# Decoder layer on one core: routing one tile in front with Newton steps for two tiles, and the up matmuls ahead of the next turns

## The chip, the cores and the metric

The kernel runs on one core of a Trainium2 chip. The metric is device time in microseconds (us) of one execution, as the median of several. An execution that is also profiled has a time of its own, and every row below is from that one execution; times in the trace are counted from the start of its span.

## The reference, cut to what matters

The layer is a causal attention, a cross attention and a gated feed-forward network with experts, each after a layer norm and with a residual. All but the last part is left alone. The last part, on 4096 tokens of 256 values:

```python
xt = layernorm(x).reshape(-1, 256)                     # 4096 tokens
scores = sigmoid(xt @ gate_w.T)                        # 16 experts, in 4 groups
...                                                    # keep the 2 best groups, then the 4 best experts
w = w / w.sum(axis=-1, keepdims=True)                  # weights of the 4 chosen
h1 = einsum('td,eid->tei', xt, W1)                     # 176 inner values per expert
h3 = einsum('td,eid->tei', xt, W3)
g = silu(h1) * h3 * combine[:, :, None]
y = einsum('tei,edi->td', g, W2)
z = silu(xt @ Ws1.T) * (xt @ Ws3.T) @ Ws2.T            # shared expert, 352 inner values
x = x + y + z
```

All values are float32. The kernel gets that precision from matmuls on a rounded format by splitting each operand in a high and a low part: high x high, high x low and low x high make one product, so each product is three matmuls.

## The kernel before, in words

The attention parts end about 1350 us into the span. Then `expert_stage` calls three stages, each with five instruction streams (SP for DMA queues, PE for matmuls, ACT, POOL, DVE) that wait for each other by semaphores. The order within a stream is the order in which the code is written; nothing schedules it.

**`route_stage`** goes over 8 tiles of 512 tokens. For each tile: `moments` on DVE (mean, variance, and 13 small steps on 4 columns with the Newton iterations of `rsqrt_steps`), `normalise` on ACT into a `row` buffer (two of them), `turn` on PE (eight 128x128 transposes into `head_ps`), ACT and DVE split them into `xt_hi` and `xt_lo`, `logits` on PE (24 matmuls of 16 columns), an exponential on ACT, `choose` on DVE (scores, the best groups, the best experts, their load, their weights), `places` on PE (prefix sums of the loads), `find_places` on DVE, which ends by writing `slot` (L529), and 16 indirect DMAs on POOL (L438), which send each token's row to the regions of its four experts in `pair_rows`. Between these stands the shared expert, in three pieces per tile: `hidden(u)` (12 matmuls of 512 columns), `tanh`, `gated`, `g_high`, `g_low`, `down(u)` (12 matmuls of 256 columns). The experts' up weights are split piece by piece on ACT and DVE meanwhile. At the stage's start ACT issues one 4 MB DMA that copies x into `sums[0]`; the shared expert's result goes to `sums[1]`.

**`pair_stage`** first loads and splits the down weights (16 pieces through four buffers: SP loads, ACT takes the high part L772, DVE and POOL the low part L835, L809); PE and SP wait for all of it. Then it runs over 144 tiles of 128 chosen rows. A step `s` issues on PE `turn_rows(s)` (2 transposes, L707), `up(s-1)` (6 matmuls of 352 columns, L717), `turn_g(s-2)` (2 transposes, L726) and `down(s-3)` (6 matmuls of 256 columns, L736). In the same step ACT does `high(s)`, `tanh(s-1)`, `g_high(s-2)`, `result(s-3)`, and DVE `low(s)`, `find(s)`, `gated(s-1)`, `g_low(s-2)`. `up(s)` waits for `low(s)` (semaphore `xt_lo_ready4`), which needs `high(s)`, which needs `turn_rows(s)`. POOL adds each result tile into `sums[s % 2]` with an indirect DMA (L815); a send waits until that of two tiles before has landed. The steps stand in a loop of 18 bodies with `UNITS` = 8 steps each. Each body starts by reading words that hold the expert numbers, and PE works out weight addresses in registers from them.

**`combine_stage`** reads both sums (8 tiles of 512 KB each), adds them on DVE (L910), and writes the output.

Of the kernel before, what the change touches and what calls it, by code (L numbers as in the profile page):

```python
# [16 lines left out]
F32 = mybir.dt.float32  # L17
# [35 lines left out]
UNITS = 8  # L53
BODIES = PAIR_TILES // UNITS
LAG = 3
WORD = 6
RING = 4
PAIR_SIGNALS = ("down_hi_done down_lo_done down_lo_done_pool xt_ps_ready xt_hi_ready4 xt_lo_ready4 "
                "pair_ready h_ready4 th_ready4 silu_ready4 g_ready4 gt_ps_ready gt_hi_ready gt_lo_ready y_ps_ready y_ready4 pe_held4 dve_held4 pool_held4 "
                "row_in0 row_in1 row_in2 row_in3 down_in0 down_in1 down_in2 down_in3 pair_sent0 pair_sent1 pair_sent2 pair_sent3").split()  # L60
COMBINE_SIGNALS = "halves_in0 halves_in1 halves_in2 halves_in3 halves_in4 halves_in5 halves_in6 halves_in7 stored5 stored6 out_ready".split()
# [19 lines left out]
ROUTE_F32 = {"token_id": JT, "spare_row": 1, "expert_no": EXPERTS, "region_row": EXPERTS, "group_before": GROUPS * GROUPS, "expert_upto": EXPERTS * EXPERTS, "tile_no": 2, "packed": 2 * 2 * (BODIES + 1)}  # L81
# [10 lines left out]
def expert_stage(nc, const, ident, consts_in, consts, x2, w_experts, out):  # L92


    rows = nc.dram_tensor("pair_rows", (PAD_REGION + P, ROW), F32).ap()
    sums = [nc.dram_tensor(f"sum{i}", (TOKENS + P, D), F32).ap() for i in range(2)]
    with ExitStack() as ctx:
# [5 lines left out]
        tile_words = sb("tile_words", [1, 2 * (BODIES + 1)], I32)  # L103
        with ExitStack() as weights:
            up_hi = weights.enter_context(nc.sbuf_tensor("up_hi", [P, EXPERTS * UP_COLS], F32R))
            up_lo = weights.enter_context(nc.sbuf_tensor("up_lo", [P, EXPERTS * UP_COLS], F32R))
            route_stage(nc, const, ident, consts_in, consts, x2, w_experts, up_hi, up_lo, counts, tile_expert, tile_row, tile_words, rows, sums)
            pair_stage(nc, const, ident, w_experts, up_hi, up_lo, tile_expert, tile_row, tile_words, rows, sums)
# [3 lines left out]
def route_stage(nc, const, ident, consts_in, consts, x2, w_experts, up_hi, up_lo, counts, tile_expert, tile_row, tile_words, rows, sums):  # L112

    with ExitStack() as ctx:
# [5 lines left out]

        ws_hi = sb("ws_hi", [P, SHARED_COLS], F32R)
        ws_lo = sb("ws_lo", [P, SHARED_COLS], F32R)
        gate_hi = sb("gate_hi", [P, KD * EXPERTS], F32R)
        gate_lo = sb("gate_lo", [P, KD * EXPERTS], F32R)
# [5 lines left out]
        x_in = [sb(f"x_in3_{i}", [P, JT, D]) for i in range(2)]  # L130
        z = sb("z", [P, JT, D])
        pad = sb("pad_row", [P, ROW])
        row = [sb(f"row{i}", [P, JT, ROW]) for i in range(2)]
        xt_hi = [sb(f"xt_hi3_{i}", [P, KD, TILE], F32R) for i in range(2)]
        xt_lo = [sb(f"xt_lo3_{i}", [P, KD, TILE], F32R) for i in range(2)]
# [3 lines left out]
        stats = sb("stats3", [P, JT, 6])  # L139
        mean_var = sb("mean_var3", [P, JT, 2])  # L140
        var = sb("var3", [P, JT])
        rstd = sb("rstd3", [P, JT])
        scratch = sb("scratch3", [P, JT])
        shift = sb("shift3", [P, JT])
        e_neg = sb("e_neg", [P, JT * EXPERTS])
        score = sb("score", [P, JT * EXPERTS])
        masked = sb("masked", [P, JT * EXPERTS])
        group_max = sb("group_max", [P, JT * GROUPS])
        greater = sb("greater", [P, JT * GROUPS * GROUPS])
        equal = sb("equal", [P, JT * GROUPS * GROUPS])  # L150
        rank = sb("rank", [P, JT * GROUPS])
        top = sb("top", [P, JT, 8])
        top_at = sb("top_at", [P, JT, 8], U32)
        chosen = sb("chosen", [P, JT * TOP * EXPERTS])
        picked = sb("picked", [P, JT * TOP * EXPERTS])
        placed = sb("placed", [P, JT * TOP * EXPERTS])
        load = sb("load", [P, JT * EXPERTS], BF16)
        tile_load = sb("tile_load", [P, EXPERTS])
        place = sb("place", [P, JT * EXPERTS])
        weight = sb("weight", [P, JT * TOP])  # L160
        weight_sum = sb("weight_sum", [P, JT])
        slot_f = sb("slot_f", [P, JT * TOP])
        slot = [sb(f"slot{i}", [P, JT * TOP], U32) for i in range(2)]
        tiles_i = sb("tiles_i", [P, EXPERTS], I32)
        tiles = sb("tiles", [P, EXPERTS])
        ends = sb("ends", [P, EXPERTS])
# [6 lines left out]
        def bank(name):  # L173
# [9 lines left out]
        LN_STEPS = 3 + 2 + 3 * NEWTON_STEPS  # L183
        names = ("ln_step moments_ready xn_ready tp_ready xt_hi_ready xt_lo_ready logit_ready e_ready route_step load_ready place_ready slot_ready h_ready th_ready silu_ready g_ready "
                 "g_hi_ready g_lo_ready down_done z_ready gate_hi_ready gate_lo_ready w_hi_done shared_lo_done up_lo_done "
                 "w_in0 w_in1 w_in2 x_loaded0 x_loaded1 z_stored x_copied sent0 sent1 counts_zero count_ready pads_ready pad_zero pads_in table_ready table_ps_ready tiles_ready").split()
        S = {n: sem(n + "3") for n in names}
        PIECES = SHARED_CHUNKS + EXPERTS
        block = ctx.enter_context(nc.Block())
# [14 lines left out]
        def _(sp):  # L204
# [15 lines left out]

            load_x(0)
            for n in range(3):
                load_w(n)
            load_x(1)
            for n in range(3, 6):
                load_w(n)
            for t in range(NT):
                if t + 2 < NT:
                    load_x(t + 2)
                for n in range(6 + 2 * t, 8 + 2 * t):  # L230
                    if n < PIECES:
                        load_w(n)
                if t > 0:
                    store_z(t - 1)
            sp.wait_ge(S["pads_ready"], 1)
# [6 lines left out]
            for i in range(2):  # L242
                sp.dma_start(sums[i][TOKENS:TOKENS + P, :], pad[:, 0:D]).then_inc(S["pads_in"], 16)
            store_z(NT - 1)
            sp.wait_ge(S["pads_in"], (EXPERTS + 3) * 16)
            sp.wait_ge(S["z_stored"], NT * 16)
            sp.wait_ge(S["x_copied"], 16)
            for i in range(2):
                sp.wait_ge(S[f"sent{i}"], NT // 2 * JT * TOP * 16)

        @block.tensor
        def _(pe):
            pe.wait_ge(consts_in, consts)

            def turn(t):
                pe.wait_ge(S["xn_ready"], t + 1)
                if t > 0:
                    pe.wait_ge(S["e_ready"], t)
                    pe.wait_ge(S["slot_ready"], t)
                for k in range(KD):  # L260
                    for j in range(JT):
                        mm = pe.transpose(head_ps[k][:, j * P:(j + 1) * P], row[t % 2][:, j, k * P:(k + 1) * P], ident[:])
                    mm.then_inc(S["tp_ready"], 1)

            def logits(t):
                pe.wait_ge(S["xt_lo_ready"], KD * (t + 1))
                if t == 0:
                    pe.wait_ge(S["gate_lo_ready"], 1)
                for j in range(JT):
                    n = 0  # L270
                    for k in range(KD):
                        for xt, gw in ((xt_hi, gate_hi), (xt_hi, gate_lo), (xt_lo, gate_hi)):
                            mm = pe.matmul(head_ps[0][:, j * EXPERTS:(j + 1) * EXPERTS], xt[t % 2][:, k, j * P:(j + 1) * P],
                                           gw[:, k * EXPERTS:(k + 1) * EXPERTS], start=(n == 0), stop=(n == 3 * KD - 1))
                            n += 1
                mm.then_inc(S["logit_ready"], 1)
# [39 lines left out]
            def tile_table():  # L316
# [3 lines left out]
                words = 2 * (BODIES + 1)  # L320
# [1789 lines left out]
```

## Time and profile before

| | us |
|---|---|
| median of the runs shown (2034.58 to 2040.79) | 2038.22 |
| the profiled execution's own time | 2047.06 |
| its span | 2045.2 |
| first and last `slot` of the eight routed tiles | 1391.0, 1605.3 |
| start of `pair_stage`, first up matmul | 1638.59, 1664.03 |
| last down matmul, start of `combine_stage` | 1999.06, 2011.80 |

The median stands 8.84 us under the profiled execution. A row of the timeline reads: start in us, duration in us, engine, line, operation, output <- inputs, number of instructions in the row, and in brackets the engine's idle time before it with what ended it. Only the last 700 us (the three stages) are touched by the change.

### The profile page before, as it was taken

Reading aid. Unit: us, or ns where it says so; the run is one execution under the profiler, and the core shown is the slowest. Engines: PE = TensorE matmul, PEld = TensorE weight load, DVE = VectorE, ACT = ScalarE, POOL = GpSimd, SP = SyncE. Lnnn points to the kernel's source line nnn. Section 1 sums busy time; section 2 is a strip of 40 time slices with the busy share of each in tenths; the row PEclk is TensorE's granted clock in tenths of the full one; section 3 lists DMA queues with packets and bytes.
Section 4 is the critical chain, followed back from the end, with each engine's and each line's share of the span. In section 5 each row is a group of like instructions: output and inputs, shape, how many; then the busy total and the mean of one; then the engine's idle time right before and its main releaser. Section 6 shows DMA issues by size and latency. Waiting matters only on the chain. (4 is left out here: it accounts for less than half of the span.)

```text
span 2045.2 us, 51133 instructions
## 1 busy us (share of the span) xinstructions
PE 1644.0 (80%) x15230; PEld 1308.0 (64%) x15294; DVE 1460.6 (71%) x5379; ACT 1118.0 (55%) x3148; POOL 1123.0 (55%) x1701
## 2 busy tenths in 40 slices
PE   6688888888789858888888888837787649999990
PEld 4576766767667745555555555526666549998990
DVE  2679898888988847777777777717656447777772
ACT  2576766666667626666666767622232245555550
POOL 0556656566566525666666666624454436666661
PEclk9899999999999968999999999957777769999995
DMA  6100001101000010000000000042333447777767
GB/s 171 41 12 12 32 12 44 32 12 33 30 25 22 22 50 17 29 31 31 31 27 25 31 31 31 26 162 91 121 131 121 150 113 115 117 114 117 115 107 264
DMA packets 104847, 137.74 MB, mean 67 GB/s; under 512 B 12432, under 2 KB 91152, under 8 KB 104432
## 3 DMA queue, kind: packets, MB, share of 16 engines
q1 hardware_dynamic: 74496, 85.16, 13.9%
q0 software_dynamic: 28416, 40.46, 10.8%
q10 hardware_dynamic: 1808, 10.49, 1.3%
q8 instruction: 73, 1.20, 0.2%
q14 instruction: 54, 0.44, 0.1%
HBM read 76.28 MB, written 63.98 MB: 69 GB/s over the span
## 5 line engine op out<-in xcount | busy, mean ns | idle before, releaser
L1951 POOL TENSOR_SCALAR_AFFINE_SELECT probs<-probs 128x254 f32<-128x254 f32 (+1 forms) x1024 | 326.2, 355 | 235.8 <-ACT probs L1909 233.5
L2017 DVE CUSTOM_DVE_ANT_0 banded<-s_q,band_sb 128x192 f32<-128x192 f32 x1024 | 304.7, 353 | 127.4 <-PE s_q L1795 127.3
L815 POOL DMA_INDIRECT sum<-ring,pair_at x144 | 224.6, 1560 | 124.4 <-issue 55.9
L1447 ACT ACTIVATE prob<-s_ps,shift 128x64 f32<-128x64 f32 x512 | 153.0, 325 | 205.8 <-DVE shift L1541 205.8
L1909 ACT ACTIVATE probs<-s_k 128x384 f32<-128x384 f32 x512 | 223.1, 488 | 67.5 <-PE s_k L1800 59.1
L438 POOL DMA_INDIRECT pair_rows<-row,slot x128 | 126.6, 989 | 126.5 <-DVE slot L529 89.8
L1466 POOL TENSOR_TENSOR prob_n<-prob,row_sum 128x512 f32<-128x512 f32 x64 | 69.1, 1080 | 206.9 <-DVE row_sum L1546 206.9
L1795 PE MATMUL s_q<-qk 32*128 32x192 f32 x1024 | 123.5, 318 | 67.4 <-DVE q L2023 49.2
L1795 PEld LDWEIGHTS s_q<-qk 32*128 32x128 f32 x1024 | 80.4, 190 | 137.9 <-DVE row_max L2017 84.6
L1373 PE MATMUL u_ps<-prob_t,kv_tok 64*64 64x64 f32 x2048 | 89.7, 228 | 64.9 <-issue 37.8
L1905 ACT ACTIVATE qk<-qk_ps,one_row_sb 128x512 fp32r<-128x512 f32 x128 | 88.0, 688 | 94.1 <-PE qk_ps L1757 93.7
L1373 PEld LDWEIGHTS u_ps<-prob_t,kv_tok 64*64 64x64 f32 x2048 | 73.2, 138 | 86.3 <-issue 84.0
L1800 PE MATMUL s_k<-q,qk 32*128 32x192 f32 x1024 | 123.5, 320 | 0.6 <-DVE q L2023 0.6
L1473 POOL TENSOR_TENSOR q_cos<-q_raw,cos 128x512 f32<-128x512 f32 x64 | 82.5, 1290 | 73.4 <-ACT q_raw L1438 71.4
L1822 PE MATMUL ot_ps<-probs,v_ext 128*32 128x192 f32 x2048 | 115.5, 345 | 1.7 <-POOL probs L1951 1.3
L1535 DVE TENSOR_TENSOR q_both<-q_cos,q_turn 64x512 f32<-64x512 f32 x128 | 110.9, 866 | 6.9 <-POOL q_turn L1478 1.8
L1447 ACT ACTIVATION_READ_ACCUMULATOR prob<-s_ps,shift 128x1 f32 x512 | 111.1, 217 | 0.0
L717 PE MATMUL h_ps<-up_hi,xt_hi 128*128 x288 | 107.1, 372 | 4.2 <-issue 1.8
L1478 POOL TENSOR_TENSOR q_turn<-q_turn,sin 128x512 f32<-128x512 f32 x64 | 81.8, 1277 | 42.6 <-DVE q_turn L1525 42.6
L717 PE MATMUL h_ps<-up_lo,xt_hi 128*128 x288 | 93.8, 326 | 0.0
L717 PE MATMUL h_ps<-up_hi,xt_lo 128*128 x288 | 93.8, 326 | 0.0
L736 PE MATMUL y_ps<-down_hi,gt_hi 88*128 x288 | 93.1, 323 | 0.3 <-issue 0.3
(273 smaller groups left out, 5455.8 us busy)
## 6 DMA issues: line engine op xcount, KB each, us to landing
ring<-pair_rows SPq DMA_DIRECT2D x144, 132.5 KB
x_in<-x SPq DMA_DIRECT2D x16, 512.0 KB, 4.8
w_stage<-w_experts SPq DMA_DIRECT2D x16, 352.0 KB, 3.3
x_res<-x SPq DMA_DIRECT2D x8, 512.0 KB, 3.8
x<-x_sb SPq DMA_DIRECT2D x8, 512.0 KB, 2.9
xn<-xn_sb SPq DMA_DIRECT2D x8, 512.0 KB, 2.9
res<-x SPq DMA_DIRECT2D x32, 128.0 KB, 2.0
enc<-ctx_in SPq DMA_DIRECT2D x32, 128.0 KB, 2.4
```

What stands on the lines that cost most here:

```text
L438: pool.indirect_dma_start(rows, bass.IndirectOffsetOnAxis(ap=slot[s % 2][:, j * TOP + k:j * TOP + k + 1], axis=0), row[s % 2][:, j, :], No ...
L717: mm = pe.matmul(h_ps[u % 2][:, 0:2 * INNER], xt[u % 2][:, k * P:(k + 1) * P], w[:, bass.ds(e * UP_COLS + k * 2 * INNER, 2 * INNER)], star ...
L815: pool.indirect_dma_start(sums[u % 2], bass.IndirectOffsetOnAxis(ap=pair_at[:, u % UNITS:u % UNITS + 1], axis=0), y[u % RING], None, compu ...
L1373: mm = pe.matmul(u_ps[64 * h:64 * h + 64, (2 * bp + b) * POS:(2 * bp + b + 1) * POS], kv_tok[i][r, bp * KV_RANK:(bp + 1) * KV_RANK], prob_ ...
L1447: last = act.activation(prob[u % 2][:, c], s_ps[:, c], ACT.Exp, scale=ATT_SCALE, bias=shift[u % 2][:, b:b + 1], accum_out=row_sum[u % 2][: ...
L1535: dve.tensor_tensor(dst[r, h, :], c_out[r, :], turned[u % 2][r, :], ALU.add).then_inc(S[name + "_ready"], 1)
L1795: mm = pe.matmul(s_ps[k][:, at], q0[u % 4][r, rows], kt[u % 4][r, cols], start=True, stop=True, skip_group_check=True)
L1800: mm = pe.matmul(st_ps[k][:, at], kt[v % 4][r, rows], q1[v % 2][r, cols], start=True, stop=True, skip_group_check=True)
L1822: mm = pe.matmul(ot_ps[h * HEAD_ROWS:(h + 1) * HEAD_ROWS, cols], v_ext[b][:, n, hh * QUAD_HEADS + h, :], probs[u % 2][:, h, n * WINDOW:(n ...
L1909: act.activation(probs[u % 2][:, h, :], st_ps[h % 2][:, 0:2 * WINDOW], ACT.Exp, scale=X_SCALE).then_inc(S["prob_ready"], 1)
L1951: last = pool.affine_select(part, part, [[0, 2], [step, count]], ALU.is_ge, zero, base=least, channel_multiplier=-step)
L2017: last = dve.tensor_tensor_reduce(banded[h % 2][:, c], s_ps[h % 2][:, c], mask_in[:, c], scale=1.0, scalar=MASKED, op0=ALU.add, op1=ALU.ma ...
```

## The change

Routing: the routing of tile `r = s + 1` is woven between the pieces of the shared expert of tile `s`, with its slots found in the same iteration; before, they were found in the next. The 24 logits matmuls of 16 columns become 6 of 512 columns, followed by an exponential on 16x512 and four small transposes back (`turn_e`). The Newton steps leave `moments` and become `scales`, done for two tiles at a time (five calls for eight tiles). There are three `row` buffers. The copy of x and the zeros of a third sum are issued by SP tile by tile, behind the first loads. `normalise(0)` stands in front of the splits of the shared weights. The down weights are loaded at the end of `route_stage`, into `raw_down`.

Tiles of chosen rows: bodies of 12 steps instead of 8, `up(s-1)` ahead of `turn_rows(s)`, three sums instead of two (a send waits for that of three tiles before), all low parts of the down weights on DVE, and PE's wait for them only at the first `down`. `combine_stage` adds three sums. The core of the diff:

```diff
-UNITS = 8
+UNITS = 12
+SUMS = 3
+ROWS = 3
...
             load_x(0)
             for n in range(3):
                 load_w(n)
             load_x(1)
+            load_x(2)
             for n in range(3, 6):
                 load_w(n)
             for t in range(NT):
...
+                start_sums(t)
...
+            sp.wait_ge(S["h_ready"], SHARED_CHUNKS * (NT - 1))
+            sp.wait_ge(S["xn_ready"], NT)
+            sp.wait_ge(S["route_step"], NT * ROUTE_STEPS)
+            for t in (NT - 3, NT - 2):
+                sp.wait_ge(S[f"sent{t % ROWS}"], (t // ROWS + 1) * JT * TOP * 16)
+            down_src = w_experts[0:HALF, SHARED_COLS + EXPERTS * UP_COLS:]
+            for n in range(4):
+                part = slice(n * 4 * DOWN_COLS, (n + 1) * 4 * DOWN_COLS)
+                sp.dma_start(raw_down[:, part], down_src[:, part]).then_inc(S["down_raw_in"], 16)
...
             turn(0)
             logits(0)
+            turn_e(0)
+            hidden(0)
+            places(0)
             for s in range(NT):
-                u = SHARED_CHUNKS * s
-                hidden(u)
-                places(s)
+                u, r = SHARED_CHUNKS * s, s + 1
                 if s > 0:
-                    down(u - 2)
+                    hidden(u)
+                if r < NT:
+                    turn(r)
...
+                if s > 0:
                     down(u - 1)
                 hidden(u + 1)
...
-                hidden(u + 2)
-                if s + 1 < NT:
-                    turn(s + 1)
+                if r < NT:
+                    logits(r)
                 down(u)
-                if s + 1 < NT:
-                    logits(s + 1)
+                if r < NT:
+                    turn_e(r)
...
+                hidden(u + 2)
+                down(u + 1)
+                if r < NT:
+                    places(r)
...
-            act.dma_start(sums[0][0:TOKENS, :], x2).then_inc(S["x_copied"], 16)
             act.wait_ge(consts_in, consts)
             act.activation(gate_hi[:], gate[:], ACT.Copy).then_inc(S["gate_hi_ready"], 1)
+            normalise(0)
             for n in range(SHARED_CHUNKS):
                 split(n)
-            normalise(0)
...
                 for s in range(count):
+                    if begin <= s - UP < end:
+                        up(wait, base, s - UP, expert(s - UP))
                     if begin <= s < end:
                         turn_rows(wait, base, s)
-                    if begin <= s - UP < end:
-                        up(wait, base, s - UP, expert(s - UP))
...
-                ring_wait(pool, sent, base, u - 2)
+                ring_wait(pool, sent, base, u - SUMS)
...
-                dve.wait_ge(S[f"halves_in{t}"], 32)
+                dve.wait_ge(S[f"halves_in{t}"], 16 * SUMS)
+                dve.tensor_tensor(halves[1][t][:], halves[1][t][:], halves[2][t][:], ALU.add).then_inc(S["two_added"], 1)
+                dve.wait_ge(S["two_added"], t + 1)
                 dve.tensor_tensor(halves[0][t][:], halves[0][t][:], halves[1][t][:], ALU.add).then_inc(S["out_ready"], 1)
```

`gap`, `spacer` and the new order of the buffers only fix where `raw_down` lies, so that it shares memory with buffers that are done by then.

**PE in the loop over tiles of chosen rows, before** (`xt_ps` is the turn of the next rows, `h_ps` the up product, `gt_ps` the turn of the gated values, `y_ps` the down product; REGISTER_ALU and ISA rows are address work of PE's sequencer):

```order
L736 MATMUL y_ps<-down_hi,gt_lo 128x256
L707 MATMUL xt_ps<-ident,ring 128x128 x2
L658 REGISTER_ALU
L717 REGISTER_ALU x2
L717 ISA
L717 MATMUL h_ps<-up_hi,xt_hi_0 128x352
L717 REGISTER_ALU
L717 MATMUL h_ps<-up_lo,xt_hi_0 128x352
L717 MATMUL h_ps<-up_hi,xt_lo_0 128x352
```

**The same place of the changed kernel:**

```order
L806 MATMUL y_ps<-down_hi,gt_lo 128x256
L734 REGISTER_ALU
L785 REGISTER_ALU x2
L785 ISA
L785 MATMUL h_ps<-up_hi,xt_hi_0 128x352
L785 REGISTER_ALU
L785 MATMUL h_ps<-up_lo,xt_hi_0 128x352
L785 MATMUL h_ps<-up_hi,xt_lo_0 128x352
```

and, where that `up` ends, the turns follow:

```order
L785 MATMUL h_ps<-up_hi,xt_lo_0 128x352
L775 MATMUL xt_ps<-ident,ring 128x128 x2
L794 MATMUL gt_ps<-ident,g_1 88x128 x2
L806 REGISTER_ALU x2
L806 ISA
L806 MATMUL y_ps<-down_hi,gt_hi 128x256
```

The pair of transposes moved from ahead of the six up matmuls to behind them. The rows that an `up` multiplies were turned, before, a whole step ahead of it; now only the two `turn_g` transposes and the six down matmuls stand between their turn and their use.

**DVE in a tile of the routing, before** (`e_neg` to `rank` order the groups, `xt_lo` is the low part of the turned tile, `slot` the rows' destinations):

```order
L540 TENSOR_TENSOR g_lo<-g,g_hi 128x512
L468 TENSOR_TENSOR xt_lo_1<-head_ps,xt_hi_1 128x512 x2
L477 TENSOR_SCALAR e_neg<-e_neg 128x64
L478 RECIPROCAL score<-e_neg 128x64
L479 TENSOR_REDUCE group_max<-score 128x16
L485 TENSOR_TENSOR greater<-group_max 128x64
```

**and of the changed kernel:**

```order
L592 CAST slot<-slot_f 128x16
L597 SCALAR_TENSOR_TENSOR g<-g,h_ps 128x512
L599 SCALAR_TENSOR_TENSOR g<-g,h_ps 128x512
L524 TENSOR_TENSOR xt_lo_0<-head_ps,xt_hi_0 128x512 x2
L603 TENSOR_TENSOR g_lo<-g,g_hi 128x512 x2
L608 TENSOR_TENSOR up_lo<-w_stage,up_hi 128x704 x2
L597 SCALAR_TENSOR_TENSOR g<-g,h_ps 128x512
L599 SCALAR_TENSOR_TENSOR g<-g,h_ps 128x512
L506 BN_STATS stats<-x_in_0 128x6 x3
L507 BN_STATS stats<-x_in_0 128x6
L509 BN_AGGR mean_var<-stats 128x2 x3
L510 BN_AGGR mean_var<-stats 128x2
```

Before, the low parts of a tile's turn were followed at once by the long run of small routing steps; now two `g_lo`, two weight splits, a gated piece and the next moments stand between them.

## Rows read from the trace of the kernel before

**Rows 1.** Windows, busy us and (instructions) of each engine, granted clock, DMA share, GB/s.

```profile
1400.00:1500.00 100.00, 76.67 (x371) 66.61 (x370) 62.75 (x217) 27.80 (x50) 55.50 (x57) 0.76 0.36 125
1800.00:1900.00 100.00, 95.89 (x700) 91.17 (x699) 73.92 (x304) 55.46 (x176) 67.58 (x44) 1.00 0.71 115
2012.00:2045.00 33.00, 0.00 (x0) 0.00 (x0) 9.80 (x8) 0.00 (x0) 0.00 (x0) 0.50 0.96 381
```

**Rows 2.** Source line L529, the last step of a tile's routing on DVE.

```profile
L529 DVE CAST slot<-slot_f x8: 174/174/175, 1391.0 to 1605.3; 128x16 uint32<-128x16 f32 x8
```

**Rows 3.** Waits from 1400 to 1600: who waited for whom, us, times, longest.

```profile
POOL pair_rows L438 <- DVE slot L529: 60.7, 6, 10.9
...
PE y_ps L311 <- DVE g_lo L540: 24.5, 6, 4.3
```

**Rows 4.** Timeline of POOL in the routing, one send of 16.

```profile
1484.01 0.97 POOL L438 DMA_INDIRECT pair_rows<-row,slot  x1 [0.32 <-issue]
```

**Rows 5.** Timeline of the routing's start, DVE and ACT.

```profile
1355.69 0.17 DVE L461 TENSOR_SCALAR var<-mean_var 128x4 f32<-128x4 f32 x1
...
1358.07 0.16 DVE L463 SCALAR_TENSOR_TENSOR shift<-mean_var,rstd 128x4 f32<-128x4 f32 x1
...
1366.89 0.84 ACT L380 ACTIVATE ws_hi<-w_stage 128x768 fp32r<-128x768 f32 x1 [16.36 <-DMA w_stage<-w_experts]
...
1370.48 2.06 ACT L387 ACTIVATE row<-x_in,shift,rstd 128x256 f32<-128x256 f32 x4
```

**Rows 6.** Timeline at the start of the tiles of chosen rows.

```profile
1638.59 17.07 SPq L689 DMA_DIRECT2D ring<-w_experts  x16
1641.37 2.74 ACT L772 ACTIVATE down_hi<-ring 88x512 fp32r<-88x512 f32 x4 [7.80 <-DMA ring<-w_experts]
...
1663.02 0.42 DVE L839 TENSOR_TENSOR xt_lo<-xt_ps,xt_hi 128x256 fp32r<-128x256 f32 x1 [3.52 <-ACT xt_hi L776]
...
1664.03 0.66 PE L717 MATMUL h_ps<-up_hi,xt_hi 128*128 x1 [0.85 <-DVE xt_lo L839]
```

**Rows 7.** Timeline of one step of that loop.

```profile
1800.48 0.38 PE L707 MATMUL xt_ps<-ident,ring 128*128 128x128 f32 x2
...
1800.62 0.41 PE L717 MATMUL h_ps<-up_hi,xt_hi 128*128 x1
...
1800.96 0.38 ACT L776 ACTIVATE xt_hi<-xt_ps 128x256 fp32r<-128x256 f32 x1
...
1801.37 0.42 DVE L839 TENSOR_TENSOR xt_lo<-xt_ps,xt_hi 128x256 fp32r<-128x256 f32 x1
...
1801.68 0.38 PE L726 MATMUL gt_ps<-ident,g 128*88 128x128 f32 x2
```

**Rows 8.** Timeline of PE where one body ends and the next begins.

```profile
1806.86 0.38 PE L707 MATMUL xt_ps<-ident,ring 128*128 128x128 f32 x2
...
1809.63 0.43 PE L707 MATMUL xt_ps<-ident,ring 128*128 128x128 f32 x2 [0.49 <-issue]
```

**Rows 9.** Timeline of the loop's last two tiles.

```profile
1996.31 0.40 DVE L857 SCALAR_TENSOR_TENSOR g<-g,pair,h_ps 128x176 f32<-128x176 f32 x1
...
1996.62 0.41 DVE L861 TENSOR_TENSOR gt_lo<-gt_ps,gt_hi 88x256 fp32r<-88x256 f32 x1
...
1996.76 0.42 PE L726 MATMUL gt_ps<-ident,g 128*88 128x128 f32 x2 [0.40 <-DVE g L857]
...
1997.52 0.38 PE L736 MATMUL y_ps<-down_hi,gt_hi 88*128 x1 [0.34 <-issue]
```

**Rows 10.** Timeline from the last down matmul to the last addition.

```profile
1999.06 0.28 PE L736 MATMUL y_ps<-down_hi,gt_lo 88*128 x1
...
2006.42 1.56 POOL L815 DMA_INDIRECT sum<-ring,pair_at  x1 [0.67 <-issue]
2011.80 4.28 SPq L891 DMA_DIRECT2D half<-sum  x8
...
2035.04 1.23 DVE L910 TENSOR_TENSOR half<-half 128x1024 f32<-128x1024 f32 x1 [1.50 <-DMA half<-sum]
```

More of the change, by code:

```diff
@@ L95, in expert_stage @@
     rows = nc.dram_tensor("pair_rows", (PAD_REGION + P, ROW), F32).ap()
-    sums = [nc.dram_tensor(f"sum{i}", (TOKENS + P, D), F32).ap() for i in range(2)]
+    sums = [nc.dram_tensor(f"sum{i}", (TOKENS + P, D), F32).ap() for i in range(SUMS)]
     with ExitStack() as ctx:
@@ new lines, in route_stage @@
+        xt_hi = [sb("xt_hi3_0", [P, KD, TILE], F32R)]
+        xt_lo = [sb("xt_lo3_0", [P, KD, TILE], F32R)]
+        row = {i: sb(f"row{i}", [P, JT, ROW]) for i in ((NT - 2) % ROWS, (NT - 3) % ROWS)}
+        e_exp = sb("e_exp", [EXPERTS, TILE])
+        chosen = sb("chosen", [P, JT * TOP * EXPERTS])
+        placed = sb("placed", [P, JT * TOP * EXPERTS])
+        picked = sb("picked", [P, JT * TOP * EXPERTS])
+        greater = sb("greater", [P, JT * GROUPS * GROUPS])
+        equal = sb("equal", [P, JT * GROUPS * GROUPS])
@@ new lines, in route_stage @@
+        weight_sum = sb("weight_sum", [P, JT])
+        slot_f = sb("slot_f", [P, JT * TOP])
+        stats = sb("stats3", [P, JT, 6])
+        spacer = sb("spacer", [P, 6 * EXPERTS])
+        reach = sb("reach", [P, EXPERTS * EXPERTS])
+        tiles_i = sb("tiles_i", [P, EXPERTS], I32)
+        tiles = sb("tiles", [P, EXPERTS])
+        ends = sb("ends", [P, EXPERTS])
+        z = sb("z", [P, JT, D])
+        row[(NT - 1) % ROWS] = sb("row_last", [P, JT, ROW])
+        xt_hi.append(sb("xt_hi3_1", [P, KD, TILE], F32R))
@@ L138, in route_stage @@
         g_lo = [sb(f"g_lo{i}", [P, TILE], F32R) for i in range(2)]
[L139 to L166, printed above, removed]
+        slot = [sb(f"slot{i}", [P, JT * TOP], U32) for i in range(ROWS)]
         behind = sb("behind", [P, 2 * EXPERTS])
@@ L268, in logits, with turn_e @@
                     pe.wait_ge(S["gate_lo_ready"], 1)
-                for j in range(JT):
[L270 to L276, printed above, removed]
+                n = 0
+                for k in range(KD):
+                    for xt, gw in ((xt_hi, gate_hi), (xt_hi, gate_lo), (xt_lo, gate_hi)):
+                        mm = pe.matmul(head_ps[0][0:EXPERTS, :], gw[:, k * EXPERTS:(k + 1) * EXPERTS], xt[t % 2][:, k, :], start=(n == 0), stop=(n == 3 * KD - 1))
+                        n += 1
+                mm.then_inc(S["logit_ready"], 1)
+            def turn_e(t):
+                pe.wait_ge(S["e_ready"], t + 1)
+                for j in range(JT):
+                    mm = pe.transpose(head_ps[0][:, j * EXPERTS:(j + 1) * EXPERTS], e_exp[:, j * P:(j + 1) * P], ident[0:EXPERTS, 0:EXPERTS])
+                mm.then_inc(S["e_turned"], 1)
             def places(t):
@@ L623, in pair_stage @@
         y = [ring[:, RING * ROW + i * D:RING * ROW + (i + 1) * D] for i in range(RING)]
-        stage = [ring[0:HALF, i * DOWN_COLS:(i + 1) * DOWN_COLS] for i in range(4)]
         xt_hi = [sb(f"xt_hi4_{i}", [P, KD * P], F32R) for i in range(2)]
@@ L880, in sb @@
             return ctx.enter_context(nc.sbuf_tensor(name, shape, dt))
-        halves = [[sb(f"half{i}_{n}", [P, JT, D]) for n in range(NT)] for i in range(2)]
+        halves = [[sb(f"half{i}_{n}", [P, JT, D]) for n in range(NT)] for i in range(SUMS)]
         S = {n: ctx.enter_context(nc.semaphore(n)) for n in COMBINE_SIGNALS}
```

272 lines of the change are left out of this document (160 added, 112 removed).

## The prediction, made before the changed kernel ran

> **What bounds the kernel now.** I read the windows first, since the change touches three stages with different limits. In the routing (one window of 100 us shown, the next one alike) PE is busy 76.67 us, at a mean granted clock of 0.76, DVE 62.75 and POOL 55.50: no engine is full [rows 1]. In the loop over chosen rows PE is busy 95.89 of 100 at a clock of 1.00, the others at most 74: there PE is the bound [rows 1]. The end is DMA, 381 GB/s with a share of 0.96 [rows 1].
>
> The line that writes the slots gives the routing's period: (1605.3 − 1391.0) / 7 = 30.6 us per tile [rows 2]. Who ends that period? The waits from 1400 to 1600 say that POOL waits 60.7 us for slots and PE 24.5 us for the shared expert's low parts, both for DVE [rows 3]; DVE works only 0.63 × 30.6 = 19.2 us per tile. So it is a chain through the engines, in which DVE does the long run of small routing steps while PE stands behind it. POOL's own floor is 16 × (0.97 + 0.32) = 20.6 us per tile [rows 4]. PE's work is 0.767 × 30.6 = 23.5 us per tile at the clock it was granted.
>
> In the loop I read one step: from the turns at 1800.48 to those three steps later at 1806.86 is 3 × 2.127 us [rows 7, 8]. PE's matmuls follow without a gap, because the rows that `up` needs were turned a whole step earlier.
>
> **The change, part by part.**
>
> *Start of the routing.* ACT had the normalised rows' scales at 1358.07 + 0.16 but stood before the weights' splits, which waited for a load until 1366.89; it began the first `normalise` at 1370.48 [rows 5]. Now `normalise` goes first and the 4 MB copy is issued in pieces behind the loads: 1370.48 − 1358.23 = 12.2. I take **−12**. Bounds: 0, if the first `hidden` waits for the weights as late as now, and −16, if the shorter logits add to it.
>
> *Seven periods of the routing.* The logits, the exponential, the turns back and the routing steps now lie between the pieces of the tile in front, and the g_low that PE waits for no longer stands behind the routing steps. The period can't fall under POOL's 20.6, and stays at 30.6 if the chain is only put in another order. PE's 23.5 is the nearest row, since it is what is left when the waits go; I add 1.7, under half of the 24.5 / 6.5 tiles = 3.8 us that PE waits for g_low per tile now, for hand-offs that remain: 25.2. 7 × (25.2 − 30.6) = **−38**; bounds −70 and 0. The Newton steps take 1358.23 − 1355.69 = 2.5 us a call [rows 5]; five calls instead of eight take 7.6 us off DVE, which isn't the bound there, so I give them nothing beyond the period. Nor is the third row buffer priced: it lets `normalise` run ahead of POOL. The weights' tail after the last slot (33 us to 1638.59) loses a last `down` or so: **−2**, bounds −10 and +10, the latter if the 2.9 MB of down weights that SP now loads there, behind two tiles' sends, land late.
>
> *Start of the pair stage.* It begins at 1638.59 and the first `up` at 1664.03: 25.4 us [rows 6]. Now the 16 high parts wait for no load: ACT's first four took 2.74, so 16 take 10.9 [rows 6]; DVE follows with 16 low parts, and a turn's high part, low part and hand-off take some 2.5 more: 13.4. **−12**; bounds −8 and −15. POOL's five low parts are gone, and DVE's 16 hide behind ACT's 16.
>
> *The loop: the turns behind the up matmuls.* This term decides. After `turn_rows(s)` PE has only `turn_g` and `down` left, and then `up(s)`, which needs these very rows. The chain from one `up` to the next is: six up matmuls until the next instruction starts, 1801.68 − 1800.62 = 1.06; from the turns' start to ACT's high part, 1800.96 − 1800.48 = 0.48; to DVE's low part, 1801.37 − 1800.96 = 0.41; that low part, 0.42 [rows 7]; and the hand-off back to PE. Up to there it is 2.37, more than the 2.127 of today. The hand-off has two kinds of row. From the end of a gated value (1996.31 + 0.40) to its turn at 1996.76 it is 0.05. From the end of a low part (1996.62 + 0.41) to the down matmuls at 1997.52 it is 0.49, with the releaser "issue": matmuls whose weight address PE's sequencer works out in registers behind the semaphore [rows 9]. The first `up` of the stage is of that kind as well: 1664.03 − 1663.44 = 0.59, at half the clock [rows 6]. The changed order has the same REGISTER_ALU and ISA rows between the wait and the first up matmul, so I take 0.49: a step of **2.86 us**. Today this delay is paid ahead of time, since the wait is long over when the sequencer comes to it. 144 × (2.86 − 2.127) = +106; bounds 0.05 and 0.59, so +42 and +120.
>
> By the Trainium skill, Perfetto Trace Analysis, section Sequencer-only Instruction (DRAIN, etc), the sequencer waits for its semaphores, executes, and only then fetches the next instruction. The rows with 0.49 and 0.59 agree with it; by it the register work can't be done while the low part is awaited. Against it, the Trainium skill, TensorE: Matmul & The Clock Gate, section Step-by-step: what each phase is for, has PE pull weight loads ahead of matmuls in flight; if that covered the delay, it would be rival A below.
>
> Other loops don't bind: DVE is busy 0.74 × 2.127 = 1.6 us a step, and POOL sends in 1.56 plus an idle 0.3.
>
> *Bodies of 12.* From 1664.03 to the last down at 1999.06 are 335 us; 144 × 2.127 = 306 leave 29. Three steps of filling and draining are 6.4, so a boundary between bodies costs (29 − 6.4) / 17 = 1.3; the step at one of them takes 1809.63 − 1806.86 = 2.77, and the ones behind it are slow as well [rows 8]. Six boundaries go: −8. At the eleven left, reading a third word adds work, but PE already stands idle 0.7 us a step, which hides about half: −8. Together **−16**; bounds −8 and −22. Loop in all **+90**.
>
> *Third sum.* After the last down at 1999.06, four more sends run, the last from 2006.42, to 2011.80 [rows 10]: they were behind. With a slower step and no wait for the send of two tiles before, POOL has caught up, and one send and its landing remain: **−6**, bounds −8 and 0. In the combination 4.2 MB more are read: at 381 GB/s [rows 1] that is +11; the added 1.23 us addition per tile [rows 10] lies under the loads. **+11**, bounds +8 and +15.
>
> **Sum:** −12 − 38 − 2 − 12 + 90 − 6 + 11 = **+33**. The profiled execution (2047.06, span 2045.2) would become 2080; the runs' median of 2038.22 stands 8.8 under it and becomes 2071.
>
> **The rivals.**
>
> *A, faster: the hand-off is hidden.* If the sequencer has done the address work before the wait ends, the hand-off is 0.05 and the step 2.42: 144 × 0.293 − 16 = +26 for the loop, and −33 in all: **2005**. For it: the weight addresses don't depend on the awaited data. Against it: both rows of such a matmul behind a fresh wait. It decides at a hand-off of 0.28; under that the change is faster. 0.18.
>
> *B: PE's order doesn't stall at all*, the step stays at 2.127 because some other work covers the chain, and only six boundaries are saved: −8 instead of +90, so 1971. Against it: 2.37 us of chain before any hand-off. 0.04.
>
> *C: the routing falls to POOL's floor*, 20.6 a tile: −32 more, 2039, no change. For it: PE's 23.5 is at a clock of 0.76, and matmuls that aren't interrupted are granted more. Against it: every piece still passes PE, ACT and DVE in turn. 0.12.
>
> *D: the routing doesn't gain*, because the interleaved pieces keep PE waiting and its clock low: +38, 2109. 0.07.
>
> **How the numbers follow.** The forecast has 0.59, its own range 2030 (POOL near its floor) to 2098 (0.59 of hand-off, a period of 27). About 0.3%, 6 us, is what a measurement can tell from no change. Faster: A, B, a third of C and a little of the forecast, 0.28. Same: the rest of C and the forecast's lower end, 0.11. Slower: the forecast and D, 0.61. The range reaches to A and up to the forecast's upper end: 2002 to 2100, leaving out B, D and the tails.
>
> **What would show it.** In the loop: starts of the turns 2.86 us apart (2.42 in A), PE busy some 72 of 100 us, an idle time of about 0.7 in front of the first up matmul of a step, ended by DVE's `xt_lo` or by issue. In the routing: `slot` eight times, 25 us apart, the first near 1379. The first `up` about 13 us after the stage begins; POOL's last send right behind the last down; a combination of about 40 us. The prediction is wrong if the steps stay near 2.1, or if PE works on at 95 of 100 in the loop.

## The result, and the profile after

The changed kernel takes 2065.06 us (median of 4 runs, 2061.72 to 2067.65) against 2036.4 us of the kernel before (4 runs, 2027.59 to 2040.79). The ratio is 1.0145 with a 95% interval of [1.0107, 1.0183]: slower by 22 to 37 us, a little over 1%. The forecast was 2071, slower.

The profiled execution has a span of 2059.8 us, 14.6 over that of before. The attention parts, which the change doesn't touch, ended 18.4 us earlier in it (the first instruction of the routing at 1331.2, not 1349.6); in the profiles of the experiments below that point lies between 1333 and 1340, at 1333 also in a kernel that differs from the one before in the order of two statements of the loop over chosen rows alone. So it is taken for scatter from one execution to another, and it is left out when the three changed stages are taken by themselves: 2059.8 − 1331.2 = 728.6 us against 695.6, **+33.0**. The prediction wrote +33 for its sum too, but its terms add up to +31, so that the forecast should have read 2069; the slip of 2 us changes nothing in what follows. By its terms:

| stretch | before | after | difference | forecast |
|---|---|---|---|---|
| routing's start to the first slot | 41.4 | 26.8 | −14.6 | −12 |
| first slot to the last | 214.3 | 176.6 | −37.7 | −38 |
| last slot to the pair stage | 33.3 | 41.7 | **+8.4** | −2 |
| pair stage to the first up matmul | 25.4 | 14.1 | −11.3 | −12 |
| first up to the last down matmul | 335.0 | 417.3 | **+82.3** | +90 |
| last down to the combination | 12.7 | 8.3 | −4.4 | −6 |
| combination to the end | 33.4 | 43.7 | +10.3 | +11 |

The windows of the changed kernel (busy us of each engine, granted clock, DMA share, GB/s) answer to [rows 1]:

```profile
1357.00:1457.00 100.00, 70.89 (x372) 55.96 (x373) 75.07 (x265) 39.61 (x67) 64.10 (x64) 0.86 0.59 190
1800.00:1900.00 100.00, 83.38 (x562) 75.45 (x561) 56.60 (x250) 44.01 (x142) 54.53 (x35) 1.00 0.58 93
```

In the routing PE is busy 71 us of 100 instead of 77, but at a clock of 0.86 instead of 0.76, and DVE has risen from 63 to 75. In the loop PE has fallen from 96 to 83. The same view from the first slot to the last, seven tiles, before and after:

```profile
1391.00:1605.30 214.30, 159.09 (x758) 136.23 (x756) 140.66 (x496) 61.09 (x111) 110.67 (x112) 0.77 0.35 119
1358.00:1534.60 176.60, 130.49 (x674) 102.94 (x674) 128.54 (x440) 67.09 (x112) 111.88 (x112) 0.86 0.59 191
```

PE works 18.6 us a tile instead of 22.7, and stands idle 6.6 instead of 7.9. What it waits for most, after the change:

```profile
PE y_ps L352 <- DVE g_lo L603: 21.2, 13, 3.1
PE head_ps L323 <- DVE counts L571: 16.9, 7, 3.9
```

`counts` holds how many rows each expert has got so far; PE needs it for `places`. The line of the slots, which answers to [rows 2]:

```profile
L592 DVE CAST slot<-slot_f x8: 174/174/176, 1358.0 to 1534.6; 128x16 uint32<-128x16 f32 x8
```

(1534.6 − 1358.0) / 7 = 25.2 us per tile instead of 30.6. One step of the loop, in order of time, answers to [rows 7]:

```profile
1800.69 0.42 PE L785 MATMUL h_ps<-up_hi,xt_hi 128*128 x1 [0.47 <-DVE xt_lo L902]
...
1801.76 0.38 PE L775 MATMUL xt_ps<-ident,ring 128*128 128x128 f32 x2
...
1802.18 0.38 ACT L843 ACTIVATE xt_hi<-xt_ps 128x256 fp32r<-128x256 f32 x1 [1.45 <-PE xt_ps L775]
...
1802.60 0.42 DVE L902 TENSOR_TENSOR xt_lo<-xt_ps,xt_hi 128x256 fp32r<-128x256 f32 x1 [1.09 <-ACT xt_hi L843]
...
1803.50 0.42 PE L785 MATMUL h_ps<-up_hi,xt_hi 128*128 x1 [0.44 <-DVE xt_lo L902]
...
1804.57 0.38 PE L775 MATMUL xt_ps<-ident,ring 128*128 128x128 f32 x2
```

From up to up it is 2.81 us. What was added up before can be read off here: 1801.76 − 1800.69 = 1.07 for the six up matmuls, 0.42 to the high part, 0.42 to the low part, 0.42 for it, which ends at 1803.02, and 0.48 until the next up matmul at 1803.50. The waits in the loop from 1700 to 1900 name the two that PE stands in front of, its weight load and the matmul:

```profile
PEld h_ps L785 <- issue: 47.0, 70, 1.3
PE h_ps L785 <- DVE xt_lo L902: 27.3, 65, 0.5
```

PE stands in front of `up` in 70 steps, 47 us in all for its weight loads: 0.67 a step. The end of the routing and the start of the pair stage, which answers to [rows 6], on SP:

```profile
1540.68 2.39 SPq L269 DMA_DIRECT2D raw_down<-w_experts  x4
1544.42 20.76 SPq L275 DMA_DIRECT2D pair_rows<-pad_row  x16
...
1567.43 0.44 SPq L235 DMA_DIRECT2D sum<-z  x1
```

and on ACT and PE:

```profile
1562.53 1.02 ACT L444 ACTIVATE z<-y_ps 128x1024 f32<-128x1024 f32 x1 [3.75 <-PE y_ps L352]
...
1576.33 8.42 ACT L839 ACTIVATE down_hi<-raw_down 88x512 fp32r<-88x512 f32 x16 [12.78 <-PEq L121]
...
1590.38 0.66 PE L785 MATMUL h_ps<-up_hi,xt_hi 128*128 x1 [10.25 <-DVE xt_lo L902]
```

The 16 padding transfers take 20.76 us to issue behind the four loads of the down weights, and the last tile's z (its shared expert's result, 512 KB into a sum) follows only at 1567.43; the pair stage begins at 1576.3. What ends the routing is this store of z: in every profile here the pair stage begins 0.4 to 0.9 us after it has landed. Its rows before, and its row among the DMA issues before and after (queue, count, KB each, us to landing):

```profile
1632.54 1.02 ACT L394 ACTIVATE z<-y_ps 128x1024 f32<-128x1024 f32 x1 [12.39 <-PE y_ps L311]
...
1634.11 0.45 SPq L219 DMA_DIRECT2D sum<-z  x1
```

```profile
sum<-z SPq DMA_DIRECT2D x1, 512.0 KB, 4.0
```

```profile
sum<-z SPq DMA_DIRECT2D x1, 512.0 KB, 8.4
```

From the last slot to the end of ACT's z it is 29.0 us instead of 28.3; from there to SP's issue 3.9 instead of 0.5; to landing 8.4 instead of 4.0. The differences, 0.7 + 3.3 + 4.4, are the whole growth of this stretch. The end of the loop, which answers to [rows 10]:

```profile
2007.74 0.28 PE L806 MATMUL y_ps<-down_hi,gt_lo 88*128 x1
...
2010.27 1.56 POOL L877 DMA_INDIRECT sum<-ring,pair_at  x1 [0.30 <-issue]
2016.05 0.33 SPq L954 DMA_DIRECT2D half<-sum  x1
```

POOL's last send starts 2.5 us behind the last down matmul; before, it was 7.4.

### The profile page after: what moved, and what is told of

The parts are those of the page before. It is cut to its first block and busy times, and to the rows that moved or that the text cites. A ratio compares the mean times of both kernels' runs of the same rounds, so it can differ in the third digit from the quotient of the medians.

```text
span 2059.8 us, 50796 instructions
## 1 busy us (share of the span) xinstructions
PE 1612.6 (78%) x15118; PEld 1262.8 (61%) x15182; DVE 1454.0 (71%) x5353; ACT 1115.3 (54%) x3148; POOL 1115.9 (54%) x1696
## 5 line engine op out<-in xcount | busy, mean ns | idle before, releaser
L843 ACT ACTIVATE xt_hi<-xt_ps 128x256 fp32r<-128x256 f32 x144 | 55.1, 383 | 227.9 <-PE xt_ps L775 227.9
L902 DVE TENSOR_TENSOR xt_lo<-xt_ps,xt_hi 128x256 fp32r<-128x256 f32 x144 | 61.2, 425 | 163.3 <-ACT xt_hi L843 163.3
L785 PEld LDWEIGHTS h_ps<-up_hi,xt_hi 128*128 128x128 f32 x288 | 54.9, 191 | 109.3 <-issue 109.3
L1542 POOL TENSOR_TENSOR q_cos<-q_raw,cos 128x512 f32<-128x512 f32 x64 | 82.3, 1286 | 70.7 <-ACT q_raw L1507 68.7
L1891 PE MATMUL ot_ps<-probs,v_ext 128*32 128x192 f32 x2048 | 110.9, 335 | 1.2 <-POOL probs L2020 0.8
L488 POOL DMA_INDIRECT pair_rows<-row,slot x80 | 79.9, 999 | 53.5 <-DVE slot L592 30.6
```

The source lines that it names most:

```text
L785: mm = pe.matmul(h_ps[u % 2][:, 0:2 * INNER], xt[u % 2][:, k * P:(k + 1) * P], w[:, bass.ds(e * UP_COLS + k * 2 * INNER, 2 * INNER)], star ...
L1891: mm = pe.matmul(ot_ps[h * HEAD_ROWS:(h + 1) * HEAD_ROWS, cols], v_ext[b][:, n, hh * QUAD_HEADS + h, :], probs[u % 2][:, h, n * WINDOW:(n ...
```

## The experiments

The stretches below are those of the table, of each run's own profile. The kernel before, run again beside them, took 2033.58 us beside the first four experiments, 2036.66 beside the next four and 2035.98 beside the last two.

**The turns first again.** The changed kernel with the order of before in the loop:

```diff
                 for s in range(count):
-                    if begin <= s - UP < end:
-                        up(wait, base, s - UP, expert(s - UP))
                     if begin <= s < end:
                         turn_rows(wait, base, s)
+                    if begin <= s - UP < end:
+                        up(wait, base, s - UP, expert(s - UP))
```

> The changed kernel with one pair of statements in the order of before: the turns of the next rows stand ahead of the up matmuls again. My theory (the chain of turn, high part, low part and hand-off back to the up matmuls sets the step): the step falls from 2.83 to 2.13 us, the loop from 417 us to about 144 x 2.127 + 6.4 + 11 x 1.3 = 327, the whole to about 2065 - 90 = 1975. Rival 1 (the third sum, the bodies of 12 or the third word of expert numbers slow the loop): the step stays over 2.5 us and the whole over 2010. Rival 2 (the routing's gain only looks like one because of the untouched attention part's own scatter): the loop falls, but the first slot to the last still takes 25 us a tile; if that went back to 30 it would be so.

1982.07 us, ratio to before 0.9735 [0.9706, 0.9763]. The loop takes 329.6 us instead of 417.3; the other stretches stay within 0.3 us of the changed kernel's, but for the seven tiles of the routing, which take 1.1 more (the slots are 25.4 us apart). Neither rival holds. A window and five starts of a step:

```profile
1800.00:1900.00 100.00, 95.93 (x704) 91.87 (x703) 74.30 (x308) 55.42 (x177) 69.53 (x45) 1.00 0.75 118
```

```profile
1810.80 0.39 PE L775 MATMUL xt_ps<-ident,ring 128*128 128x128 f32 x2
...
1812.93 0.38 PE L775 MATMUL xt_ps<-ident,ring 128*128 128x128 f32 x2
...
1816.04 0.43 PE L775 MATMUL xt_ps<-ident,ring 128*128 128x128 f32 x2 [0.83 <-issue]
...
1818.61 0.38 PE L775 MATMUL xt_ps<-ident,ring 128*128 128x128 f32 x2
...
1820.86 0.38 PE L775 MATMUL xt_ps<-ident,ring 128*128 128x128 f32 x2
```

PE is busy 96 of 100 again. From 1810.80 to 1812.93 it is 2.13. The next step, 3.11, is one where a body ends.

**Up first alone.** The kernel before, with only the order of those two statements changed (the same diff with the signs turned).

> The kernel before with nothing changed but the order of two statements: up matmuls ahead of the turns of the next rows. My theory: a step of 2.83 us instead of 2.127, 144 x 0.70 = +101, and half of the 17 boundaries between bodies (1.3 us each) hidden in the idle time: -11; in all +90, about 2128. Rival (the longer step comes from the third sum or the bodies of 12): within 15 us of the kernel before.

2103.86 us in a single run, against 2033.58: +70. The loop takes 414.9 us instead of 335.0, and POOL's tail (last down to the combination) 8.3 instead of 12.7, with two sums. The +90 that was expected of the loop is +80: its steps are 2.81 us, and a boundary between bodies costs 0.4 us instead of 1.3 to 1.4, so more of it is hidden than the half that was put. So the order alone makes the long step, and bodies of 12 and the third sum have no part in it. The low parts and the up matmuls behind them:

```profile
1812.29 0.42 DVE L839 TENSOR_TENSOR xt_lo<-xt_ps,xt_hi 128x256 fp32r<-128x256 f32 x1 [1.06 <-ACT xt_hi L776]
...
1813.20 0.42 PE L717 MATMUL h_ps<-up_hi,xt_hi 128*128 x1 [0.43 <-DVE xt_lo L839]
...
1815.10 0.43 DVE L839 TENSOR_TENSOR xt_lo<-xt_ps,xt_hi 128x256 fp32r<-128x256 f32 x1 [1.06 <-ACT xt_hi L776]
...
1815.92 0.42 PE L717 MATMUL h_ps<-up_hi,xt_hi 128*128 x1 [0.34 <-DVE xt_lo L839]
```

1813.20 − 1812.71 = 0.49. The second hand-off is 0.39, and that step one of 2.72 us: in each body of 8 it is the one step whose expert number needs no shift out of its word, so two instructions of address work stand ahead of its first up matmul instead of three. In the changed kernel two steps of 12 are such ones, 2.71 and 2.74 us among steps of 2.81, every sixth.

**A fixed expert.** The changed kernel, the up matmuls always with expert 0 (which leaves out the choice of the expert's up weights):

```diff
-                        up(wait, base, s - UP, expert(s - UP))
+                        up(wait, base, s - UP, 0)
```

> The changed kernel, with the up matmuls always taking the weights of expert 0, so that no weight address is worked out in registers in front of them (the choice of the expert's up weights is left out). My theory that the hand-off of 0.48 us is address work behind the semaphore: it falls to about 0.05 to 0.1, the step to about 2.42, the whole by 144 x 0.4 = 58 to about 2007. Rival (the 0.48 is the time in which PE's sequencer or its queue wakes up after any wait): step 2.81 to 2.85, 2065.

2023.27 us (single run). Hand-off and step fell as the theory said:

```profile
1813.45 0.42 DVE L902 TENSOR_TENSOR xt_lo<-xt_ps,xt_hi 128x256 fp32r<-128x256 f32 x1 [1.89 <-ACT xt_hi L843]
...
1814.02 0.40 PE L785 MATMUL h_ps<-up_hi,xt_hi 128*128 128x352 f32 x1
```

1814.02 − 1813.87 = 0.15, and 1815.06 − 1812.61 = 2.45 us between turns. The loop takes 374.3 us, 43 less, not 58: the step fell by 0.36 and not by 0.4, as the hand-off is 0.15, and a body of 12 steps fell from 34.26 to 30.60 us, by 3.66 instead of 12 x 0.36 = 4.3. Two of the twelve steps had been shorter than 2.81 before, and the boundary costs 1.2 us instead of 0.7.

**The address ahead of the wait.** The same result as the changed kernel:

```diff
             def up(wait, base, u, e):
+                held = pe.to_reg(e * UP_COLS)
+                at = pe.snap(held, min_val=0, max_val=(EXPERTS - 1) * UP_COLS)
                 wait("xt_lo_ready4", u)
...
-                        w[:, bass.ds(e * UP_COLS + k * 2 * INNER, 2 * INNER)]
+                        w[:, bass.ds(at + k * 2 * INNER, 2 * INNER)]
```

> The changed kernel with the first offset of the up weights worked out in a register ahead of the wait for the low part: three of the four register instructions then stand in front of the wait, one behind it, and the result is the same. My theory: the hand-off falls from 0.48 to between 0.1 and 0.25 us, the step to 2.43 to 2.6, the whole by 33 to 55 to between 2010 and 2032. Rival (waking up): 2065.

2045.87 us, ratio to before 1.0065 [1.0043, 1.0087]; the changed kernel's own interval begins at 1.0107. The gain is some 20 us, the loop's 396.9 against 417.3, short of the 33 to 55: step and hand-off both stand a little above what was expected, and a boundary costs 1.1 us instead of 0.7.

```profile
1811.53 0.38 PE L775 MATMUL xt_ps<-ident,ring 128*128 128x128 f32 x2
...
1812.37 0.42 DVE L904 TENSOR_TENSOR xt_lo<-xt_ps,xt_hi 128x256 fp32r<-128x256 f32 x1 [0.87 <-ACT xt_hi L845]
...
1813.08 0.42 PE L787 MATMUL h_ps<-up_hi,xt_hi 128*128 x1 [0.24 <-DVE xt_lo L904]
...
1814.15 0.38 PE L775 MATMUL xt_ps<-ident,ring 128*128 128x128 f32 x2
```

The hand-off is 1813.08 − 1812.79 = 0.29 and the step 2.62. Of the three instructions of address work that stood between the wait and the first up matmul, one is left there. With three, one and none behind it the hand-off is 0.48, 0.29 and 0.15: it is address work in the larger part, and 0.15 of it is something else.

**Two sums.** From the kernel with the turns first:

```diff
-SUMS = 3
+SUMS = 2
...
-                sp.dma_start(sums[2][part, :].rearrange("(j p) d -> p j d", p=P), ...).then_inc(S["zeros_in"], 16)
...
-                dve.tensor_tensor(halves[1][t][:], halves[1][t][:], halves[2][t][:], ALU.add).then_inc(S["two_added"], 1)
```

> From the kernel with the turns first (1982.07 us): two sums instead of three again, so the combination reads 8 tiles twice and not three times, and a send waits for that of two tiles before. My theory: the combination takes 33 us instead of 43.8 (-10.4), POOL's tail behind the last down 12.6 instead of 8.3 (+4.4), the loop's steps stay at 2.13: -6, about 1976. Rival (the third sum is what lets the loop of turns-first run at 2.13 with bodies of 12): steps grow by 0.1 us or more, so +14 and slower than 1982.

1984.92 us, 0.975 [0.973, 0.977]: as a whole not told apart from three sums. The combination is 10.4 us shorter and POOL's tail 4.3 longer, both as expected; but the loop takes 339.3 us instead of 329.6. The waits in it show why:

```profile
ACT ring L853 <- DMA sum<-ring,pair_at: 58.3, 63, 1.9
```

In the kernel with three sums no such wait is listed: ACT's result has to wait for a buffer that a send still reads, as POOL falls behind where each send waits for that of two tiles before. The rival had the sign right. By these stretches the third sum is worth 9.7 + 4.3 − 10.4 = 3.6 us at a step of 2.13 us, less than the two medians can tell apart. At 2.8 us a step it can't pay: the order alone, with two sums, has the same tail of 8.3 us and no longer loop.

**Padding first.** From the kernel with the turns first, the four loads of `raw_down` moved on SP from ahead of the padding transfers to behind them, ahead of the last z:

```diff
+            sp.dma_start(rows[PAD_REGION:PAD_REGION + P, :], pad[:]).then_inc(S["pads_in"], 16)
...
             for n in range(4):
                 part = slice(n * 4 * DOWN_COLS, (n + 1) * 4 * DOWN_COLS)
                 sp.dma_start(raw_down[:, part], down_src[:, part]).then_inc(S["down_raw_in"], 16)
-            sp.dma_start(rows[PAD_REGION:PAD_REGION + P, :], pad[:]).then_inc(S["pads_in"], 16)
             store_z(NT - 1)
```

> From the kernel with the turns first: the four loads of the down weights stand behind the padding rows of the regions on SP, not ahead of them. Theory 1 (the tail of the routing, 41.7 us after the last slot, is bound by the bytes that its transfers move, whatever their order): last slot to the first high part of the down weights within 2 us of 41.6, 1982 +- 3. Theory 2 (the 17 padding transfers stand in SP's queue behind the 2.9 MB and end the stage): that stretch is 5 to 9 us shorter, about 1975.

1987.02 us, 0.9753 [0.9731, 0.9774]. The stretch from the last slot to the pair stage grew from 41.5 to 48.6, which neither theory allowed. The row of the last z among the DMA issues, first with the turns first, then here:

```profile
sum<-z SPq DMA_DIRECT2D x1, 512.0 KB, 8.7
```

```profile
sum<-z SPq DMA_DIRECT2D x1, 512.0 KB, 17.4
```

The last z is now issued at once when ACT has written it, 1.6 us sooner than before the edit, but takes 17.4 us to land behind the down weights instead of 8.7. Theory 2 falls: the padding alone doesn't end the stage. Theory 1 is not enough either, as the same bytes took 7 us longer in another order: what counts is when this one store lands, which the pair stage waits for.

**Newton steps for one tile.** From the kernel with the turns first:

```diff
-        SCALE_BATCHES = ((0, 1), (1, 3), (3, 5), (5, 7), (7, 8))
+        SCALE_BATCHES = tuple((t, t + 1) for t in range(NT))
...
-                if s % 2 == 1 and s < NT - 2:
-                    scales(s // 2 + 2)
+                if s + 2 < NT:
+                    scales(s + 2)
```

> From the kernel with the turns first: the Newton steps for one tile at a time, in every pass (eight calls instead of five). Theory 1 (DVE isn't the routing's bound): the period of the slots stays within 0.3 us of 25.3, the whole within 4 us of 1982. Theory 2 (they lie on the chain): four passes more with 2.5 us each, +10, the period 26.7.

1991.31 us, 0.9776 [0.9755, 0.9797]. The slots:

```profile
L592 DVE CAST slot<-slot_f x8: 174/174/175, 1367.0 to 1553.2; 128x16 uint32<-128x16 f32 x8
```

(1553.2 − 1367.0) / 7 = 26.6 us a tile against 25.4, so 8.5 us over seven tiles for three more calls of 2.5 us each. Theory 2: DVE's small steps are on the chain. PE's wait for `counts` shows it, 24.5 us against 16.9 in the changed kernel:

```profile
PE head_ps L323 <- DVE counts L571: 24.5, 7, 3.9
```

(My +10 counted four passes more; it is three.)

**The start as before.** From the kernel with the turns first:

```diff
+            act.dma_start(sums[0][0:TOKENS, :], x2).then_inc(S["x_copied"], 16)
             act.wait_ge(consts_in, consts)
...
-            normalise(0)
             for n in range(SHARED_CHUNKS):
                 split(n)
+            normalise(0)
...
-                sp.dma_start(sums[0][part, :], x2[part, :]).then_inc(S["x_copied"], 16)
```

> From the kernel with the turns first: x is copied into the first sum by one DMA at the stage's start on ACT's queue, and the first normalise stands behind the splits of the shared weights, as before. Theory: the first slot comes 12 to 15 us later after the stage's start than the 26.8 of the changed kernel, the rest as it was, about 1995. Rival (the first slot came earlier because the logits are shorter): under 4 us later.

1993.27 us (single run).

```profile
L592 DVE CAST slot<-slot_f x8: 174/174/175, 1376.4 to 1553.5; 128x16 uint32<-128x16 f32 x8
```

The stage begins at 1338.3 here, and the first slot comes 38.1 us behind that instead of 26.8. This is 11.3 us later, a little under the 12 to 15 that were expected, and so 11.3 us of the 14.6 are the copy and the place of the first `normalise`. The other 3 were not taken apart; the shorter logits lie in that stretch.

**Bodies of 24.** From the kernel with the turns first, `UNITS = 24`, and that kernel once more beside it.

> From the kernel with the turns first: bodies of 24 steps instead of 12, so 5 boundaries between bodies instead of 11 (the words of expert numbers become 5 a body). Theory (with the turns first, PE has no idle time in a step, and each boundary costs 1.75 us: steps of 3.09, 2.57, 2.24 and 2.24 instead of 2.13): the loop falls by 6 x 1.75 = 10.5, less some 0.3 for each of the two added words at the 5 that are left, so from 329.6 to about 322, the whole to about 1974. Rival (the cost goes with the steps, by more words and more address work, not with the boundaries): 1982 +- 3.

> The kernel with the turns first once more, on the same chip as the bodies of 24, so that the two can be compared: 1982 +- 4.

1990.61 us, 0.9766 [0.9738, 0.9795], against 1979.27, 0.9717 [0.9692, 0.9742] for the bodies of 12. The loop takes 339.6 us, not 322. (The 1.75 us for a boundary was also somewhat high: a body of 12 takes 27.2 us, 1.6 more than 12 x 2.13.) The first tile of a body of 24:

```profile
1703.62 0.43 PE L775 MATMUL xt_ps<-ident,ring 128*128 128x128 f32 x2 [1.26 <-issue]
...
1704.09 0.38 ACT L843 ACTIVATE xt_hi<-xt_ps 128x256 fp32r<-128x256 f32 x1 [1.23 <-PE xt_ps L775]
...
1706.29 0.43 DVE L902 TENSOR_TENSOR xt_lo<-xt_ps,xt_hi 128x256 fp32r<-128x256 f32 x1 [3.26 <-issue]
```

PE and ACT have done their part by 1704.5, but DVE begins its low part at 1706.29, after an idle time of 3.26 us whose releaser is "issue". A second idle time of 1.8 to 2.1 us follows in front of its next piece. This pair stands at four of the five boundaries, and nowhere in the kernel with bodies of 12. The trace has one thing that goes with it, a DMA queue of the kind "instruction", here from 1696 to 1712 (packets, MB, share of 16 engines):

```profile
q14 instruction: 5, 0.04, 1.1%
```

From 1712 to 1735 it moves nothing, and again four packets at each of the next three boundaries (1760 to 1768, 1817 to 1826, 1875 to 1884). With bodies of 12 the queue moves nothing at all from 1700 to 1900. So the idle time comes together with these transfers; that DVE waits for them was not tested.

## Why the prediction was right, and where it wasn't

- *The loop* decided, as forecast, and by the mechanism that was forecast: the order alone costs 80 us in the loop of the kernel before, and undoing it alone takes 88 off the changed one. The term was 90 and is 82.3. It was mis-sized in the chain: ACT starts 0.42 behind the turns, not 0.48, so that a step is 2.81, not 2.86, which is 7 us in 144 steps. The hand-off of 0.49, taken from the last tiles' rows, is 0.48.
- *Rival A*, a hidden hand-off, didn't happen, since the address work stands behind the wait; moving two of its three instructions ahead gives some 20 us back. By the Trainium skill, Perfetto Trace Analysis, section Sequencer-only Instruction (DRAIN, etc), the sequencer fetches the next instruction only when the one that waits is done; the hand-offs of 0.48, 0.29 and 0.15 agree. Of the others, B would have had steps of 2.127, C slots 20.6 us apart and D slots 30.6 apart; none of these came.
- *Bodies of 12*: −16 for the boundaries was about right in size (17 × 1.3 us before, 11 × 0.7 after), but not for the reason that I split it by. With the up matmuls first, the boundaries of bodies of 8 cost 0.4 us each, and the loop is 414.9 us with 17 of them: having fewer of them saved nothing, as the idle time in each step hides most of their cost.
- *The routing*: 25.2 us a tile, as forecast, but the number was hit by luck. I kept PE's 23.5 us of work and let most of its waits go. Instead its work fell, from 22.7 to 18.6 us a tile, and the waits hardly did, from 7.9 to 6.6: its wait for `g_lo` is 21.2 us in seven tiles instead of 24.5, and the one for `counts` rose from 7.2 to 16.9. The work that fell I had not priced: the matmuls of the logits take 13.8 us in seven tiles with the turns back, instead of 34.6, and the others run at a clock of 0.86 instead of 0.77. What each of this and the weaving gives to the period was not taken apart. A second step was wrong too: I gave the Newton steps nothing beyond the period because DVE was busy only 63%. They are worth 8.5 us of the 37.7. An engine that isn't full can still stand in the chain, and here the chain goes through DVE.
- *The tail of the routing* is the term that failed: −2 was forecast, +8.4 came, within the bound of +10 that I had kept for the 2.9 MB of down weights. Together with the pair stage's start, −2 and −12 became +8.4 and −11.3: moving the loads ahead saved 3 us and not 14. In the order written, the last z, once written, is issued 3.3 us later and lands 4.4 us more slowly than before, at a DMA share of 0.85 from 1540 to 1575; with the loads right ahead of it it lands 17.4 us after its issue. Whether it waits in SP's queue or shares the DMA engines with them was not taken apart.
- *The third sum*: −6 and +11 became −4.4 and +10.3. But the −4.4 comes with the slower step, with two sums as well.

The misses of +10 in the tail, −8 in the loop and some of 1 to 3 us nearly cancel in the sum, so that part of its closeness is luck.

The best kernel here is the changed one with the turns first: 1979 to 1982 us, 2.7 to 2.8% under the kernel before.

## What to carry to other kernels

In a loop whose engines hand a tile around, count what is left on the bottleneck engine between the moment it gives a tile away and the moment it needs it back: a work item moved ahead of that gift takes its time out of the cover. Where a matmul's address comes from a register, add the address work to every wait that is really waited for, and work the address out ahead of the wait. When several parts come in one change, time them apart: here some 55 us of gain were hidden behind two statements in another order.

## What the runs showed of the hardware that was not expected

- One register instruction of PE's sequencer behind a wait costs about 0.1 us: steps of 2.71 among steps of 2.81 where one of three is missing, and 0.19 for the two that were moved ahead.
- A boundary between bodies of a loop costs 1.3 to 1.4 us with 8 steps and two words, 1.6 with 12 steps and three words where PE has no idle time, in the long step and the three slow ones behind it. Where PE has idle time in each step, it costs less: with bodies of 12, 1.2 us at steps of 2.45, 1.1 at 2.62 and 0.7 at 2.81. With 24 steps and five words it costs some 6 at four of five, where the DMA queue of the kind "instruction" moves packets again in every body and DVE is idle for 3.1 to 3.5 us and then for 1.8 to 2.1; which causes which stays open.
- PE's granted clock in the loop stayed at 1.00, the upper of its two levels (2.4 GHz), with PE busy 83 of 100 and an idle stretch of 0.5 us in every step.
